# A graph-attention and expert-FFN kernel: the sort's counting products, lookups and first block, and the last output group, in another order

## The edit

- First pass: the lookup (four VectorE instructions that feed TensorE's 28 products) comes ahead of the split of the places instead of behind it; the product that pairs the groups goes behind the lookup's products, and its reader on VectorE behind the loop of blocks. `step1` and `picked1` get other storage.
- Second pass: TensorE makes the 16 small products of the block totals first. The eight counting products are no longer one batch but stand in ones and twos between the small products of the placing chain; they stay in PSUM (`stop=False`), the products of `spread_within` are added on top in all eight banks, and ScalarE's two copies to `off2` and `tot2` are gone, as is VectorE's addition of `off2`. The running sum over the 16 keys goes from 16 narrow additions to wider ones by four. The copy of `base` and the lookup come between the masks and the split.
- Loop of the second pass, block 0 alone: TensorE permutes and ScalarE stages it ahead of the first table tile.
- After the gathered groups: the reciprocal is taken in two parts, the second behind the first three scalings.
- FFN: the preparation is a function of its own, and that of group 12 is issued right behind that of group 11, ahead of group 11's products.

```diff
@@ -176,8 +176,8 @@
         final1 = arena[:, 6552:6552 + 2 * BLOCKS1].rearrange("p (k b) -> p k b", k=2)
-        step1 = arena[:, 8120:8120 + SIZE1 + BLOCKS1]
-        picked1 = arena[:, 0:SIZE1 + BLOCKS1]
+        step1 = arena[:, 6776:6776 + SIZE1 + BLOCKS1]
+        picked1 = arena[:, 8344:8344 + SIZE1 + BLOCKS1]
         put1_i = arena[:, 1680:1680 + 3 * BLOCKS1].bitcast(I32).rearrange("p (k b) -> p k b", k=3)
@@ -197,15 +197,13 @@
         key2 = half(17760, COLS2)
-        off2 = half(at_low, SIZE2)
-        tot2 = half(at_low + 960, SIZE2)
         spread2 = arena[:, at_low + 1920:at_low + 1920 + SIZE2 + BLOCKS2]
...
         rows2_u = half(at_low + 6780, SIZE2, U16)
-        rows2 = tot2
+        rows2 = half(at_low + 960, SIZE2)
         base2 = half(at_low + 6780, SIZE2)
-        picked2 = arena[:, 4080:4080 + SIZE2 + BLOCKS2]
+        picked2 = arena[:, 12280:12280 + SIZE2 + BLOCKS2]
         place2_u = half(7680, COLS2, U16)
@@ -719,8 +716,6 @@
             pe.transpose(bank[6][0:DIGIT, 0:P], in_group[:, :], ident[:, :]).then_inc(groups_turned, 1)
-            pe.wait_ge(groups_copied, 1)
-            pe.matmul(bank[7][:, 0:P], in_group_T[:, :], in_group_T[:, :], start=True, stop=True).then_inc(groups_paired, 1)
 
@@ -731,6 +726,9 @@
             sum_lookup(3, picked1, HIGHS + 1, BLOCKS1, lookup1_built, lookup1_summed)
+            pe.wait_ge(groups_copied, 1)
+            pe.matmul(bank[6][:, P:2 * P], in_group_T[:, :], in_group_T[:, :], start=True, stop=True,
+                      skip_group_check=True).then_inc(groups_paired, 1)
 
@@ -776,32 +774,40 @@
             pe.wait_ge(block1_staged, STEPS1)
-            count([rank2[:, 4 * m:4 * (m + 1), BLOCK2_COLS - 1, :] for m in range(4)], 4 * BLOCKS2, ranks2_summed)
             for k in range(DIGIT):
...
                                start=True, stop=True, skip_group_check=True)
-            mm.then_inc(ranks2_summed, 1)
+            mm.then_inc(block_tots_summed, 1)
+
+            def count2(*banks):
+                for at in banks:
+                    pe.matmul(bank[at][:, 0:4 * BLOCKS2], (before_h if at < 4 else ones_h)[:, :],
+                              rank2[:, 4 * (at % 4):4 * (at % 4 + 1), BLOCK2_COLS - 1, :], start=True, stop=False,
+                              skip_group_check=True)
+
+            count2(4)
             pe.wait_ge(block_tot_copied, 1)
-            pe.wait_ge(ranks2_copied, 1)
             pe.matmul(bank[1][0:DIGIT, 480:496], in_group[0:BLOCKS2, :], block_tot[:, :], start=True, stop=True,
                       skip_group_check=True).then_inc(group_tot_ready, 1)
+            count2(5, 6)
             pe.wait_ge(totals_ready, 1)
...
                       stop=True, skip_group_check=True).then_inc(prefix_ready, 1)
+            count2(7, 3)
             pe.wait_ge(group_rows_ready, 1)
...
                       stop=True, skip_group_check=True).then_inc(block_rows_ready, 1)
+            count2(0, 1)
             pe.wait_ge(within_spread, 1)
-            pe.wait_ge(ranks2_copied, 2)
-            for m in range(4):
-                mm = pe.matmul(bank[4 + m][:, 0:4 * BLOCKS2], ones_h[0:BLOCKS2, 0:P],
-                               spread_within[:, m * 4 * BLOCKS2:(m + 1) * 4 * BLOCKS2], start=True, stop=True)
-            mm.then_inc(within_summed, 1)
-            pe.wait_ge(spread_ready, 1)
-            pe.wait_ge(ranks2_copied, 2)
-            pe.matmul(bank[3][:, 0:BUCKETS], ones[0:DIGIT, 0:P], spread[:, 0:BUCKETS], start=True, stop=True).then_inc(base_ready, 1)
+            count2(2)
+            for half in ((4, 5, 6, 7), (0, 1, 2, 3)):
+                for m, at in enumerate(half):
+                    mm = pe.matmul(bank[at][:, 0:4 * BLOCKS2], ones_h[0:BLOCKS2, 0:P],
+                                   spread_within[:, m * 4 * BLOCKS2:(m + 1) * 4 * BLOCKS2], start=False, stop=True,
+                                   skip_group_check=True)
+                mm.then_inc(within_summed, 1)
             pe.wait_ge(block_rows_spread, 1)
@@ -816,13 +822,19 @@
                       skip_group_check=True).then_inc(steps2_summed, 1)
+            pe.wait_ge(spread_ready, 1)
+            pe.matmul(bank[3][:, 0:BUCKETS], ones[0:DIGIT, 0:P], spread[:, 0:BUCKETS], start=True, stop=True).then_inc(base_ready, 1)
             sum_places(mask2.rearrange("p k c b -> p k (c b)"), DIGIT, places2_masked, places2_summed)
...
             def table_step(s, b):
-                turn(s, b)
-                permute2(s, b)
+                if isinstance(s, int) and s == 0:
+                    permute2(s, b)
+                    turn(s, b)
+                else:
+                    turn(s, b)
+                    permute2(s, b)
                 project(s, b)
@@ -1120,27 +1132,28 @@
 
-            act.wait_ge(ranks2_summed, 2)
+            act.wait_ge(block_tots_summed, 1)
             act.copy(block_tot[:, :], bank[0][0:BLOCKS2, 480:496]).then_inc(block_tot_copied, 1)
-            for at, here in ((0, off2), (4, tot2)):
-                act.copy(here.rearrange("p (m n) -> p m n", m=4), psum[:, at:at + 4, 0:4 * BLOCKS2]).then_inc(ranks2_copied, 1)
             act.wait_ge(x_terms_ready, 1)
...
             def table_step(s, r):
+                if isinstance(s, int) and s == 0:
+                    stage2(s, r)
                 copy_xnT(s, r % 2)
...
                     normalize(s + 2, r % 2)
-                stage2(s, r)
+                if not isinstance(s, int) or s > 0:
+                    stage2(s, r)
                 mark_rows2(s + 2, r % 2)
...
 
-            act.wait_ge(lookup2_built, 5)
-            act.wait_ge(act_rows2_ready, 1)
+            act.wait_ge(places2_masked, 4)
             for n in range(2):
                 normalize(n, n)
+            act.wait_ge(act_rows2_ready, 1)
             for n in range(2):
@@ -1452,15 +1465,13 @@
                                    last1[:, 1, :].unsqueeze(2).broadcast_to([P, HIGHS, BLOCKS1]), ALU.add))
-            step.mark(vec.tensor_tensor(step1[:, final], final1[:, 1, :], final1[:, 0, :], ALU.subtract))
+            step(vec.tensor_tensor(step1[:, final], final1[:, 1, :], final1[:, 0, :], ALU.subtract))
+            lookup(picked1, first1, lambda m, at: step1[:, at], HIGHS, BLOCKS1, lookup1_built)
             split_place(place1_u, row1_u, slot1_u, row1, slot1, places1_summed, BLOCK1_SLOTS, BLOCKS1)
...
             vec.tensor_copy(in_group_T[:, :], bank[6][0:DIGIT, 0:P]).then_inc(groups_copied, 1)
-            lookup(picked1, first1, lambda m, at: step1[:, at], HIGHS, BLOCKS1, lookup1_built)
-            vec.wait_ge(groups_paired, 1)
-            step(vec.tensor_tensor(same_group[:, :], bank[7][:, 0:P], before[:, :], ALU.mult))
 
@@ -1506,6 +1517,8 @@
 
+            vec.wait_ge(groups_paired, 1)
+            step.mark(vec.tensor_tensor(same_group[:, :], bank[6][:, P:2 * P], before[:, :], ALU.mult))
             vec.wait_ge(x_loaded, 32)
@@ -1568,30 +1581,37 @@
             vec.tensor_tensor(moments[:, 5, :], moments[:, 1, :], moments[:, 4, :], ALU.mult).then_inc(moments_ready, 1)
-            vec.wait_ge(base_ready, 1)
-            vec.tensor_copy(base[:, :], bank[3][:, 0:BUCKETS]).then_inc(base_read, 1)
             vec.wait_ge(within_summed, 1)
-            vec.wait_ge(ranks2_copied, 2)
             four = "p (m n) -> p m n"
-            within2 = psum[:, 4:8, 0:4 * BLOCKS2]
-            step(vec.scalar_tensor_tensor(rows2_u.rearrange(four, m=4), within2, float(BLOCK2_SLOTS - 1), tot2.rearrange(four, m=4),
-                                          ALU.add, ALU.add))
+            step(vec.tensor_scalar(rows2_u.rearrange(four, m=4), psum[:, 4:8, 0:4 * BLOCKS2], float(BLOCK2_SLOTS - 1), None, ALU.add))
             step(vec.tensor_scalar(rows2_u, rows2_u, 4, None, ALU.logical_shift_right))
             step(vec.tensor_copy(rows2, rows2_u))
-            first_rows(first2, rows2, DIGIT, BLOCKS2)
+            by_four = first2[:, BLOCKS2:].rearrange("p (g j b) -> p g j b", j=4, b=BLOCKS2)
+            rows_by_four = rows2.rearrange("p (g j b) -> p g j b", j=4, b=BLOCKS2)
+            step.mark(vec.memset(first2[:, 0:BLOCKS2], 0.0))
+            step.mark(vec.tensor_copy(by_four[:, :, 0, :], rows_by_four[:, :, 0, :]))
+            step(vec.tensor_tensor(by_four[:, :, 1, :], rows_by_four[:, :, 0, :], rows_by_four[:, :, 1, :], ALU.add))
+            for j in range(2, 4):
+                step(vec.tensor_tensor(by_four[:, :, j, :], by_four[:, :, j - 1, :], rows_by_four[:, :, j, :], ALU.add))
+            for g in range(1, 4):
+                step(vec.tensor_tensor(by_four[:, g, 3, :], by_four[:, g, 3, :], by_four[:, g - 1, 3, :], ALU.add))
+            step(vec.tensor_tensor(by_four[:, 1:4, 0:3, :], by_four[:, 1:4, 0:3, :],
+                                   by_four[:, 0:3, 3, :].unsqueeze(2).broadcast_to([P, 3, 3, BLOCKS2]), ALU.add))
+            vec.wait_ge(within_summed, 2)
```

(52 more changed lines are left out.)

## What the kernel has to compute

```python
# x (6250, 256), src and dst (100000,), edge_weight (100000,)
h     = layernorm(x)
feats = einsum('nf,hfo->hno', h, W)                 # 4 heads of 64
z     = s_self[:, src] + s_neigh[:, dst]            # scores of both ends of each edge
e     = where(z > 0, z, 0.2 * z) * edge_weight
alpha = softmax of e over the edges with one src    # per head
out   = segment_sum(alpha * feats[:, dst], src) + bias
x     = x + relu(out)
# FFN on h = layernorm(x): 8 experts, the two best are chosen once from the mean of h
y     = sum over 2 experts of w_e * (gelu(h @ W1[e] + b1[e]) @ W2[e] + b2[e])
x     = x + layernorm(y + h) * gamma + beta
```

## Baseline

| | |
|---|---|
| median of 3 runs | 2093.91 us (2089.13 to 2095.51) |
| profiled execution, its own time | 2092.1 us |
| its span | 2090.2 us |
| PE busy | 1383.5 us, 66% |
| DVE busy | 1579.6 us, 76% |
| ACT busy | 1314.3 us, 63% |
| POOL busy | 1169.1 us, 56% |
| chain that ended last | PE 29%, issue 21%, DVE 18%, DMA 14%, POOL 13% |

### One profiled run, no edit

How to read it: one execution, slowest core, us unless ns; L and a number is a source line. 1 busy time by engine, 2 the same in 40 slices (tenths; PEclk the granted TensorE clock), 3 DMA queues, 4 the chain that set the end, 5 groups by cost and what they waited for, 6 DMA issues and landing times.

```text
span 2090.2 us, 67269 instructions
## 1 busy us (share of the span) xinstructions
PE 1383.5 (66%) x21474; PEld 1047.4 (50%) x21474; DVE 1579.6 (76%) x5093; ACT 1314.3 (63%) x5611; POOL 1169.1 (56%) x1160
## 2 busy tenths in 40 slices
PE   1321365653676666767677677767676378999997
PEld 0211144542455555555555555555565265566665
DVE  9899899994778878878878878788788784344445
ACT  4666057752778788888788788888888363322221
POOL 1676048767777777777777777777777330000000
PEclk9555599975656656575656565565756589999999
DMA  8001013356333333333333333333333001000000
GB/s 262 5 7 25 0 25 49 64 34 91 106 107 108 106 107 107 107 108 106 108 107 107 107 107 108 106 108 107 107 107 107 24 1 48 21 20 20 10 20 30
DMA packets 124395, 157.16 MB, mean 75 GB/s; under 512 B 65382, under 2 KB 95546, under 8 KB 124347
## 3 DMA queue, kind: packets, MB, share of 16 engines
q0 software_dynamic: 59264, 121.41, 23.2%
q1 hardware_dynamic: 65082, 35.16, 6.5%
HBM read 135.72 MB, written 20.77 MB: 75 GB/s over the span
## 4 chain that ended last, share of the span: by engine, by line
PE 29%; issue 21%; DVE 18%; DMA 14%; POOL 13%; DVEq 3%; ACT 1%; SPq 0%; POOLq 0%; ACTq 0%
DMA arena<-table,idx 12%; POOL arena L662 10%; PE psum L983 8%; PE psum L993 8%; PE psum L895 6%; DVE arena L1691 5%; PE psum L740 3%; POOL parts L646 3%; DVE arena L1481 2%; DVEq L461 2%; DMA parts<-arena,put 1%; PE psum L858 1%; DVE ez L1714 1%; PE psum L946 1%; DVE arena L1364 1%
## 5 line engine op out<-in xcount | busy, mean ns | idle before, releaser
L662 POOL DMA_INDIRECT arena<-table,idx x880 | 844.1, 959 | 268.8 <-issue 212.7
L1691 DVE SCALAR_TENSOR_TENSOR arena<-arena,shrink,psum 128x65 f32 x1760 | 491.5, 279 | 61.9 <-DVE arena L1691 1.8
L1197 ACT ACTIVATE arena<-psum,neg_max 128x64 f32<-128x64 f32 x1760 | 383.8, 329 | 117.3 <-DVE mx L1760 117.3
L895 PE MATMUL psum<-arena 64*32 64x65 f32 x14080 | 281.0, 285 | 9.2 <-DVE arena L1691 3.4
L858 PE MATMUL psum<-ident_b,in_bucket 128*128 128x128 bf16 x220 | 54.7, 248 | 322.0 <-DVE ez L1714 318.1
L1177 ACT COPY ss_blocks<-ss_rows 32x4 f32 x1760 | 247.6, 187 | 11.9 <-issue 4.2
L895 PEld LDWEIGHTS psum<-arena 64*32 64x32 f32 x14080 | 220.5, 135 | 46.0 <-issue 17.0
L883 PE MATMUL psum<-ident,arena 128*128 128x128 f32 x880 | 223.1, 401 | 2.5 <-ACT arena L1197 2.1
L875 PE MATMUL psum<-ident,arena 128*128 128x128 f32 x880 | 222.8, 405 | 2.3 <-DVE arena L1730 2.2
L740 PE MATMUL psum<-arena 128*96 128x64 f16 (+1 forms) x1744 | 91.8, 207 | 195.5 <-DVE arena L1481 98.2
L646 POOL DMA_INDIRECT parts<-arena,put x120 | 171.3, 1427 | 54.6 <-issue 32.0
(11 more groups left out here) (303 smaller groups left out, 2463.6 us busy)
## 6 DMA issues: line engine op xcount, KB each, us to landing
arena<-table,idx POOLq DMA_INDIRECT x880
table<-arena SPq DMA_DIRECT2D x49, 132.0 KB, 1.7
X<-in_x_dram SPq DMA_DIRECT2D x1, 6144.0 KB
out_dram<-arena SPq DMA_DIRECT2D x11, 512.0 KB, 2.9
parts<-arena SPq DMA_DIRECT2D x4, 1040.0 KB, 10.7
parts<-arena,put POOLq DMA_INDIRECT x232, 2.1
arena<-parts SPq DMA_DIRECT2D x12, 256.0 KB, 4.9
arena<-in_L_ffn_W_dram SPq DMA_DIRECT2D x4, 256.0 KB, 3.4
```

Source lines behind the costliest of these rows:

```text
L662: pool.indirect_dma_start(rows_ring[:, c, :], None, table, bass.IndirectOffsetOnAxis(ap=idx[:, c:c + 1], axis=0)).then_inc(rows_gathered[j ...
L895: mm = pe.matmul(bank[3 + 2 * b + e][h * ROWS:(h + 1) * ROWS, c * (F_OUT + 1):(c + 1) * (F_OUT + 1)], probs[at, b, c * P + h * ROWS:c * P ...
L1197: e = act.activation(probsT[:, b, at], bank[b][:, at], ACT.Exp, bias=neg_max[:, LANES * j + 1 + c:LANES * j + 2 + c])
L1691: ins = vec.scalar_tensor_tensor(here, here, shrink[:, j % 3, n:n + 1], bank[3 + 2 * (j % 2) + e][:, c * (F_OUT + 1):(c + 1) * (F_OUT + 1) ...
```

## Measured

Change in run time: -0.67%.

| | before | after |
|---|---|---|
| median | 2094.48 us (2089.13 to 2095.51, 4 runs) | 2078.89 us (2076.8 to 2082.07, 4 runs) |
| ratio | | 0.9933, 95% interval 0.9917 to 0.9948 |
| profiled execution: its own time, its span | 2092.1, 2090.2 us | 2079.74, 2078.0 us |

The account below looks back on a forecast made before the run. The prediction took one engine's chain to set the time in both placings and the FFN's end; 2.1 + 10.1 + 0.5 + 6.1 = 18.8 us off 2093.9 gave 2075.1 us, predicted as 2075 us, between 2067 and 2086.

Parts of the forecast that it names:

- First pass, 2.1 us forecast: First placing: lookup summed during the split; blocks start 2.4 us sooner, less 0.27 given back behind the loop; gain 2.1 us.
- Second pass, 10.1 us forecast: Second placing: 4.6 us before group totals, 0.3 base copy, 1.2 running sum, 1.16 addition, 1.9 filled wait, 0.9 looked-up rows.
- What the placings save should reach the end: Loops and gathered groups behind the placings: they run at a steady pace, so the placings' savings should reach the end.
- scatters that swallow the gain: Second loop, milder case: paced by scatters landing, it swallows its 10 us, leaving 2085 us; no separate chance given.
- Reciprocal, 0.5 us forecast: After the gathered groups: splitting the reciprocal gives about 0.5 us.
- FFN, 6.1 us forecast: FFN's end: last group's 4.6 us preparation fits a 6.7 us idle stretch, closing TensorE's 4.23 us gap; gain 6.1 us.
- The clock term: FFN's last 32 products: 8.86 us at mean granted clock 0.82 become 7.0 us at the pace of the 96 before.
- The rival named for the other side: Gathered groups, 1100 us: slower pace, 0.1 us more on each of 220 groups costs 22 us, giving 2097; no separate chance.

## Review

### Why the prediction was right in direction and in range, and 3 us too large

The main cause of the measured 15.6 us: VectorE and TensorE wait less for each other in the sort's placings, above all in the second, and the last FFN group is prepared in an idle stretch. In the profiled executions the placings put the second loop's looked-up rows 12.6 us earlier (283.99 to 271.43 us), and the FFN's end gained 5.9 us; the new order of the FFN alone, on the kernel before, gave a ratio of 0.9966 (0.9955 to 0.9977), and the second pass's part alone 0.9965 (0.9951 to 0.9979). About 4 us of the gain were lost again in the gathered groups, and about 1.4 us (3 us in the profiled pair) in the second loop.

- **First pass, 2.1 us forecast: held.** Summing the lookup during the split took away VectorE's wait of 2.09 us; at the second pass's last rank addition the kernel was 2.15 us ahead. Over all traces it is 1.3 to 2.2 us: four kernels with the old first pass came there at 225.4 to 226.3 us, six with the new one at 224.1 us.
- **Second pass, 10.1 us forecast: 10.4 us measured up to the looked-up rows.** The kernels with the old second pass needed 57.0 to 57.7 us from the last rank addition to there, those with all of the new one 47.3 us. Its terms fit one by one. Counted from the first product behind the ranks, the group totals' product starts 2.1 us after it instead of 6.9 us (4.6 forecast, 4.8 measured). The running sum takes 2.9 us instead of 4.2 us. The addition of 1.16 us is gone. The lookup and the base copy, 3.2 us, went into a wait of 2.3 us. With five of the eight counting products put ahead of the chain again, where the change leaves one, the looked-up rows came 1.8 us later, so the place of the other four in the gaps is worth that.
- **The first scatter, not in the sum: 0.75 us lost.** TensorE now stands idle for 4.6 us ahead of the first block, and its products take 1.46 us at a granted clock of 0.50, which is 1.2 GHz, where they took 0.87 us at 1.00 (2.4 GHz), with the lookup's products right ahead of them. These 0.6 us are most of the 0.75. By the Trainium skill's page "TensorE: Matmul & The Clock Gate", section "What's actually happening", these are the two states of the clock, and idleness leads to the slower one; the trace agrees. On the timeline of the changed kernel, and in its windows:

```profile
271.66 1.46 PE L738 MATMUL psum<-arena 128*96 128x64 f16 x16 [4.60 <-DVE arena L1492]
```

```profile
271.60:273.20 1.60, 1.54 (x18) 1.57 (x18) 1.60 (x3) 0.00 (x0) 0.00 (x0) 0.50 0.00 0
```

- **"What the placings save should reach the end": the step that failed.** It took the two long loops as of fixed length. The gathered groups became 3.9 us longer, 1110.85 to 1114.71 us, because one gather of the 24 in each turn takes about 0.1 us more. The runs show what brings that on: the change leaves VectorE with nine instructions fewer ahead of its loop of groups. With nine one-column memsets put ahead of that loop the eighth gather fell back from 1.16 to 1.05 us and the gathers to 1110.2 us, and the kernel took 2075.14 us, 18.2 us less than the kernel before beside it (2093.33 us), near the 18.8 us forecast. With the same memsets behind the loop, on the same chip, it was 1.14 us, 1114.3 us and 2079.43 us. The single runs overlap (2073.82 to 2078.17 and 2076.62 to 2080.12 us, four each), the lengths of the gathers don't. Moving TensorE's instructions by four in the kernel before changed nothing (1.05 us, 1110.5 us). The five kernels with VectorE's loop nine instructions earlier all took 1114.3 to 1116.1 us, the five at the old place 1110.2 to 1110.9 us. When VectorE enters the loop doesn't tell them apart: its first instruction on gathered rows comes 13.4 to 14.3 us after the first gather in the former and 13.5 to 14.7 us in the latter. No place but these two was tried. How the place of VectorE's instructions reaches GpSimd stays open. The Trainium skill's page "Runtime: NRT & Kernel Launch", section "Instruction fetch mechanics", says that instructions are fetched in blocks of 256 and that a branch to a block no longer held fetches it anew. No fetch shows in the middle of the gathers: for 600 to 1600 us the list of DMA queues holds one queue, here before and then after, and no instruction queue.

```profile
q0 software_dynamic: 38046, 107.20, 39.0%
```

```profile
q0 software_dynamic: 37888, 106.77, 38.9%
```

- **The second loop: a milder form of the same miss.** First to last scatter took 3.05 us more in the profiled execution. The prediction had named scatters that swallow the gain, at 10 us. The place is one wait, 13.5 us for 10.2 us, and its cause is the store of the self scores, 98 KB in packets of 16 bytes: with the store cut in two the longest wait fell to 6.6 us and the loop from 221.9 to 216.6 us. During the store the 16 DMA engines are busy all the time at 19 GB/s, where the loop before it moves 48 GB/s at a share of 0.35, and the scatters issued meanwhile land after 11.2 to 14.7 us in the kernel before, for a median of 2.9 us over the loop. The store lands 16 to 20 us after its issue, about 6 GB/s before (98 KB in 16.1 us), while a table tile of 132 KB lands in 1.7 us. That agrees with the Trainium skill's page "DMA: Bandwidth & Descriptors", section "Specifications", which puts full rate at transfers of 512 bytes and more. In the six kernels with the second pass's change and the whole store it took 17.8 to 19.5 us, in the three without 16.1 to 16.8 us. The loop took 219.4 to 221.9 us in these six and 218.8 to 219.6 us in these three, so it gave back 1.4 us on average, and the 3.05 us of the profiled pair are its most. Why the store is longer there was not found.
- **Reciprocal, 0.5 us forecast, without a measured term behind it: about 0.8 us.** The first product behind the denominators comes 3.3 us after them in every kernel with the reciprocal in two parts and 4.3 us after them in the others. Up to the FFN's first product the stretch takes 83.2 to 84.3 us with the two parts and 84.4 to 85.0 us without, 0.9 us less in the profiled pair.
- **FFN, 6.1 us forecast: 6.2 us**, both in the changed kernel and in the kernel with this part alone, from the first of the last 128 products to the end (41.6 to 35.4 us). The clock term was right: closing the gap of 4.23 us also kept the granted clock at 1.00 for the last 32 products, which had taken 8.86 us at a mean of 0.81 and now take 6.9 us.

The rival named for the other side, a slower pace of all 220 groups, had the right place and under a fifth of its size: 3.9 us instead of 22 us, and not by when the loop starts, since kernels that start it at 505.9 and 507.9 us have the short gathers and kernels that start it at 503.1 and 508.4 us the long ones.

### What to carry to other kernels

A chain that passes between two engines in small steps is shortened by taking whatever isn't on it out of the way: big products go into the gaps between the small ones, and sums stay in PSUM where the next product can be added to them. In this case such gains could be read from the timeline to within 1 us, which is also what single executions of one stretch differ by. What can't be read from it is whether a long loop behind keeps its pace: compare the first-to-last time of every loop of both traces, and where one differs though none of its instructions were changed, pad the instruction stream ahead of it and time it again, with the same padding behind it as the control.

### What the hardware showed that was not expected

- The place of VectorE's loop in its instruction stream changed the length of one of 24 indirect gathers issued by GpSimd, 1.04 to 1.05 us or 1.13 to 1.16 us, and with it a stretch of 1110 us by 4 us. Nine memsets, under a microsecond of work, made the kernel 4.3 us faster than the same memsets 1100 us later (2075.14 and 2079.43 us).
- One store of 98 KB in 16-byte packets kept all DMA engines busy (share 1.00 at 19 GB/s) and held up the indirect scatters of another queue by 10 to 13 us.
